# Attention in a mixture-of-experts kernel: reciprocals spread by VectorE and turned on TensorE, exchange blocks of 768 bytes, another order of the work

**Profile.** The page is one execution under the profiler, slowest core; times in us unless marked ns, Lnnn a source line. Parts: engine busy times, 40 slices in busy tenths (PEclk is TensorE's granted clock), DMA queues, the critical chain, the costliest instruction groups (busy, mean ns, idle before and its releaser), DMA issues. The chain is left out here.

```text
span 789.3 us, 15701 instructions
## 1 busy us (share of the span) xinstructions
PE 706.0 (89%) x4481; PEld 550.9 (70%) x4482; DVE 476.3 (60%) x1751; ACT 361.9 (46%) x1068; POOL 423.3 (54%) x506
## 2 busy tenths in 40 slices
PE   8889999669999999967899999997979878899998
PEld 5379956559999999844566666665656554689965
DVE  1824465672233232337778899999899846255557
ACT  3566612243222222145565655556556413777612
POOL 1177237425554852273749486969595635066640
PEclk9999999759999999997999999999999978999999
DMA  9746435339897783298977778787777863355547
GB/s 324 288 121 193 129 116 162 115 102 336 313 325 270 226 230 117 78 383 282 348 259 246 260 237 261 235 265 253 251 246 249 268 205 124 105 161 159 157 141 249
DMA packets 101036, 173.41 MB, mean 220 GB/s; under 512 B 10977, under 2 KB 77793, under 8 KB 99937
## 3 DMA queue, kind: packets, MB, share of 16 engines
q1 hardware_dynamic: 79392, 117.03, 44.8%
q0 software_dynamic: 10944, 30.03, 12.4%
q10 hardware_dynamic: 10624, 25.46, 9.3%
HBM read 111.86 MB, written 60.62 MB: 219 GB/s over the span
## 5 line engine op out<-in xcount | busy, mean ns | idle before, releaser
L2181 POOL TENSOR_TENSOR work<-work,region_ac 128x386 f32<-128x386 f32 x128 | 119.5, 942 | 66.6 <-ACT work L1693 29.7
L1706 ACT ACTIVATE work<-work 128x129 f32<-128x129 f32 (+1 forms) x256 | 114.1, 447 | 88.0 <-DVE work L1838 86.9
L1863 DVE STREAM_TRANSPOSE region_bd<-work 128x384 f32<-128x384 f32 x128 | 73.3, 572 | 14.5 <-DMA c_blocks<-region_bd 8.3
L1515 PE MATMUL psM<-region_ac,work 128*128 128x256 f32 x256 | 69.8, 398 | 10.6 <-DVE acc L1881 10.6
L1504 PE MATMUL psL<-region_bd,work 128*64 128x256 f32 (+1 forms) x512 | 57.9, 348 | 21.5 <-DMA region_bd<-c_blocks 20.0
L1477 PE MATMUL psY<-work,region_ac 128*128 128x256 f32 x256 | 71.9, 404 | 2.1 <-ACT work L1700 2.1
L1504 PEld LDWEIGHTS psL<-region_bd,work 128*64 128x64 f32 x512 | 32.5, 141 | 54.8 <-DMA region_bd<-c_blocks 31.4
L1367 POOL DMA_INDIRECT d_pairs<-work,home x47 | 46.3, 985 | 44.1 <-DVE home_f L1119 25.6
L1356 POOL DMA_INDIRECT b_pairs<-work,home x39 | 38.1, 977 | 50.2 <-DVE work L1063 47.1
L1037 ACT ACTIVATE work<-work 128x512 f32<-128x512 f32 x39 | 24.6, 630 | 86.5 <-DVE work L1056 86.5
L1515 PEld LDWEIGHTS psM<-region_ac,work 128*128 128x128 f32 x256 | 49.4, 197 | 20.3 <-DVE work L1872 13.2
(11 more groups left out here) (367 smaller groups left out, 1572.7 us busy)
## 6 DMA issues: line engine op xcount, KB each, us to landing
c_blocks<-region_bd SPq DMA_DIRECT2D x64, 512.0 KB
region_bd<-c_blocks SPq DMA_DIRECT2D x64, 512.0 KB, 4.8
region_bd<-in_b_w ACTq DMA_DIRECT2D x37, 512.0 KB, 5.7
work<-d_rows SPq DMA_DIRECT2D x47, 132.0 KB, 2.2
a_slots<-work SPq DMA_DIRECT2D x19, 256.0 KB, 3.3
region_bd<-in_b_w SPq DMA_DIRECT2D x1, 4096.0 KB, 15.1
region_bd<-in_d_w SPq DMA_DIRECT2D x1, 4096.0 KB, 19.7
work<-d_pairs SPq DMA_DIRECT2D x16, 256.0 KB, 4.3
```

The costliest lines, as they stand in the source:

```text
L1515: last = pe.matmul(psM[:, i * DIM:(i + 1) * DIM], c_oT[:, j % 2, i * P:(i + 1) * P], c_wo[:, j, :], start=(j == 0 and i == 0), stop=(j == ...
L1706: nc.scalar.activation(c_p[:, j % 2, o, a:z], c_sc[:, o, a:z], ACT.Exp, scale=-1.0, bias=c_min[:, o, i:i + 1], accum_out=c_sum[:, j % 2, o ...
L1863: nc.vector.transpose(out=c_x1[:, p % 2, :, (QT + 1) * o:(QT + 1) * (o + 1), :].rearrange("p b i q -> p i b q"), in_=c_p[:, j % 2, o, 1:1 ...
L2181: pool.tensor_tensor(c_bm[:, 2 * (j % 2) + o, :], c_mp, c_bias[:, 2 * j + o, :], ALU.subtract).then_inc(C.bm_ready, 1)
```

**Timings so far.**

| what | value |
|---|---|
| time, median of 3 runs | 795.98 us (793.9 to 796.94) |
| profiled execution: its own time | 791.01 us |
| its span | 789.3 us |
| mean granted TensorE clock | 0.952 |
| TensorE matmul busy | 706.0 us (89%) |
| TensorE weight load busy | 550.9 us (70%) |
| VectorE busy | 476.3 us (60%) |
| ScalarE busy | 361.9 us (46%) |
| GpSimd busy | 423.3 us (54%) |
| DMA, mean rate | 220 GB/s |
| value matmuls of attention (L1504), first and last start | 359.8 and 647.9 us |

**Reference program.**

```python
x = x + ffn(moe(x))
# attention with 16 heads of 64, one key/value head shared by all, one null key in front
xn = layernorm(x, g_in)
q = (xn @ Wq) * 64 ** -0.5                    # 16 heads
k, v = split(xn @ Wkv); k = [nk, k]; v = [nv, v]
sim = q @ k.T + [null_bias, bias[h]]          # causal, masked
attn = softmax(sim)                           # exp(sim - max) / sum
out = layernorm((attn @ v) @ Wo, g_out)
x = x + moe2(out)
```

**Modification.** The reciprocals of the sums no longer go through DRAM. VectorE spreads them over 64 columns for each head (`c_over`), TensorE turns them behind the queries of a later pair into the other half of the same PSUM bank, and ScalarE's copy of the queries takes both halves at once, 512 elements for a partition instead of 256. The copy's factor, -1/8, stays on them, so the values are scaled by -8 ahead of time. The pieces of the exchange shrink from eight blocks' rows to six, 768 bytes. In `dve_batch` the multiplication `dve_o` moves ahead of the second turn of the weights, layer norm work and dispatch steps move to other places, and in `act_batch` the copy of the turned rows for routing (`act_zT`) and the normalising of rows change their places.

```diff
@@ -27,7 +27,7 @@
...
 BLOCK = QT * P + P
-PIECE = (2 * BLOCK + SEQ) // 4
+PIECE = 2 * BLOCK // 4
 ORDER = (1, 0)
...
@@ -285,7 +286,8 @@
...
         d_wr = d_wr.rearrange("p (r n) -> p r n", r=DEEP * PAIR)
-        c_x1, c_x2 = carve(d_b2, [8 * PIECE, 8 * PIECE])
+        c_x1, c_x2, c_over, c_v = carve(d_b2, [8 * PIECE, 8 * PIECE, 3 * SEQ, 2 * QT * DH])
+        c_over = c_over.rearrange("p (r i o n) -> p r i o n", r=3, i=QT, o=2)
         d_b2 = d_b2.rearrange("p (e n) -> p e n", e=16)
...
@@ -1470,12 +1472,18 @@
...
-            if j == 0:
+            if j == 0 and b is not None:
                 pe.wait_ge(C.xnT_ready, 2 * b + 2)
             wait(pe, C.qr_ready, k)
-            for c in range(KD):
-                last = pe.matmul(psY[:, 0:SEQ], c_wq[:, c, j * P:(j + 1) * P], c_xnT[:, odd, c, :],
-                                 start=(c == 0), stop=(c == KD - 1))
+            if b is not None:
+                for c in range(KD):
+                    last = pe.matmul(psY[:, 0:SEQ], c_wq[:, c, j * P:(j + 1) * P], c_xnT[:, odd, c, :],
+                                     start=(c == 0), stop=(c == KD - 1))
+            r = k - LAG - 2
+            if r >= 0:
+                pe.wait_ge(C.rec_ready, r + 1)
+                for i in range(QT):
+                    last = pe.transpose(psY[:, SEQ + i * P:SEQ + (i + 1) * P], c_over[:, r % 3, i, :, :].rearrange("p o n -> p (o n)"), ident[:, :])
             last.then_inc(C.qr_mm, 1)
...
@@ -1498,7 +1506,7 @@
...
             wait(pe, C.o_ready, p)
-            weights = c_x2[:, p % 2, :, 0:2 * (QT + 1), :].rearrange("p a (o i) q -> p o i a q", o=2)
+            weights = c_x2[:, p % 2, :, :, :].rearrange("p a (o i) q -> p o i a q", o=2)
             for n, queries, blocks in ((0, slice(0, SEQ), slice(0, QT)), (1, slice(P, SEQ), slice(QT, QT + 1))):
...
@@ -1692,16 +1701,18 @@
...
-        def act_queries(act, k, j):
+        def act_queries(act, k, j, new):
             act.wait_ge(C.qr_mm, k + 1)
-            wait(act, C.s_mm, k - 1)
-            nc.scalar.mul(c_qr[:, j % 2, :], psY[:, 0:SEQ], -(float(DH) ** -0.5)).then_inc(C.qr_ready, 1)
+            wait(act, C.s_mm, min(k - 1, NPAIR * BATCH))
+            wait(act, C.o_ready, k - LAG - 3)
+            a, z = 0 if new else SEQ, 2 * SEQ if k >= LAG + 2 else SEQ
+            nc.scalar.mul(c_qr[:, j % 2, a:z], psY[:, a:z], -(float(DH) ** -0.5)).then_inc(C.qr_ready, 1)
...
             act.wait_ge(C.score_ready, 2 * p + ORDER.index(o) + 1)
-            wait(act, C.blocks_turned, 3 * (p - 2) + ORDER.index(o) + 1)
+            wait(act, C.blocks_turned, 2 * (p - 2) + ORDER.index(o) + 1)
             for i, (a, z) in enumerate(((0, KEYS0), (KEYS0, KEYS))):
...
@@ -1745,14 +1756,15 @@
...
                     act_exp(act, p + 1, j + 1, ORDER[0])
+                if j == 4 and not last:
+                    act_rowsT(act, b + 1, 1 - odd)
+                act_queries(act, p + 3, j + 3, not (last and j + 3 >= NPAIR))
+                if j == 2 and b >= 2:
+                    act_zT(act, b - 2)
+                if more:
+                    act_exp(act, p + 1, j + 1, ORDER[1])
                 if j == 3 and not last:
                     act_normal_rows(act, b + 1)
-                if j == 4 and not last:
-                    act_rowsT(act, b + 1, 1 - odd)
-                if not (last and j + 3 >= NPAIR):
-                    act_queries(act, p + 3, j + 3)
-                if more:
-                    act_exp(act, p + 1, j + 1, ORDER[1])
                 act_load_d(act, p)
...
@@ -1761,8 +1773,6 @@
...
                     act_out(act, b - 1)
-                if j == 2 and b >= 2:
-                    act_zT(act, b - 2)
                 if j == 7 and last:
...
@@ -1820,8 +1832,8 @@
...
             wait(dve, C.pv_mm, 8 * (b - 1))
-            nc.vector.scalar_tensor_tensor(out=c_v[:, b % 2, :, :], in0=values_x[:, :, 0:DH], scalar=1.0,
-                                           in1=nvb[:, :].unsqueeze(1).to_broadcast([P, QT, DH]), op0=ALU.mult, op1=ALU.subtract
+            nc.vector.scalar_tensor_tensor(out=c_v[:, b % 2, :, :], in0=values_x[:, :, 0:DH], scalar=-float(DH) ** 0.5,
+                                           in1=nvb[:, :].unsqueeze(1).to_broadcast([P, QT, DH]), op0=ALU.mult, op1=ALU.add
                                            ).then_inc(C.v_ready, 1)
...
@@ -1841,17 +1853,16 @@
...
             dve.wait_ge(C.p_ready, 4 * p + 4)
-            wait(dve, C.blocks_turned, 3 * p)
+            if p >= 1:
+                dve.wait_ge(C.rec_ready, p)
             nc.vector.reciprocal(c_rec, c_sum[:, j % 2, :, :].rearrange("p o i -> p i o")).then_inc(C.rec_done, 1)
...
             dve.wait_ge(C.rec_done, p + 1)
-            for i in range(QT):
-                last = nc.vector.transpose(out=c_x1[:, p % 2, :, 2 * (QT + 1) + i, :].rearrange("p b (o n) -> p b o n", o=2),
-                                           in_=c_rec[:, i, :].unsqueeze(1).unsqueeze(3).to_broadcast([P, 4, 2, 16]))
-            last.then_inc(C.blocks_turned, 1)
+            wait(dve, C.qr_mm, p + 3 if p >= 3 else 0)
+            nc.vector.tensor_copy(c_over[:, p % 3, :, :, :], c_rec.unsqueeze(3).to_broadcast([P, QT, 2, DH])).then_inc(C.rec_ready, 1)
...
@@ -1868,10 +1879,9 @@
...
             wait_dma(dve, C.blocks_loaded, 0, p)
+            dve.wait_ge(C.qr_ready, p + LAG + 3)
             wait(dve, C.wo_mm, p - 1)
-            nc.vector.tensor_tensor(c_oT[:, j % 2, :].rearrange("p (i a q) -> p i a q", i=QT, a=4),
-                                    psL[:, 0:SEQ].rearrange("p (i a q) -> p i a q", i=QT, a=4),
-                                    c_x2[:, p % 2, :, 2 * (QT + 1):, :].rearrange("p a i q -> p i a q"), ALU.mult).then_inc(C.o_ready, 1)
+            nc.vector.tensor_tensor(c_oT[:, p % 2, :], psL[:, 0:SEQ], c_qr[:, (j + LAG + 2) % 2, SEQ:2 * SEQ], ALU.mult).then_inc(C.o_ready, 1)
...
@@ -2063,17 +2073,15 @@
...
                 dve_place(dve, b - 3, psX)
-            if j == 2 and b >= 3:
                 dve_dest(dve, b - 3)
...
                 dve_counted(dve, b - 3)
-            if j == 4 and b >= 2:
+            if j == 5 and b >= 2:
                 dve_best(dve, b - 2, 0)
-            if j == 5 and b >= 2:
+            if j == (5 if last else 6) and b >= 2:
                 dve_onehot(dve, b - 2, 0)
-            if j == (5 if last else 6) and b >= 2:
+            if j == (5 if last else 7) and b >= 2:
                 dve_best(dve, b - 2, 1)
-            if j == (5 if last else 7) and b >= 2:
                 dve_onehot(dve, b - 2, 1)
...
@@ -2091,45 +2099,44 @@
...
                     dve_v(dve, b)
-                if j == 3 and not last:
-                    dve.wait_ge(C.row_step, 4 * b + 6)
-                    dve_row_moments(dve, b + 1)
-                    dve_row_variances(dve, b + 1)
                 if more:
...
                     dve_scores(dve, p + 1, j + 1, ORDER[0])
+                if s >= 0:
+                    dve_o(dve, s, s % NPAIR)
                 dve_blocks(dve, p, j, ORDER[1])
...
                 dve_recs(dve, p)
-                if s >= 0:
-                    dve_o(dve, s, s % NPAIR)
                 if j == 4 and not first:
                     dve_out_raw(dve, b - 1)
-
-                if j == 2 and not last:
-                    dve.wait_ge(B.combined, 2 * b + 4)
-                    dve_row_stats(dve, b + 1)
                 if j == 5 and not first:
...
                     dve_out_variances(dve, b - 1)
+                dve_dispatch(dve, b, j, last)
+                if j == 3 and not last:
+                    dve_row_shift(dve, b + 1)
                 if more:
                     dve_scores(dve, p + 1, j + 1, ORDER[1])
+                if j == 2 and not last:
+                    dve.wait_ge(B.combined, 2 * b + 4)
+                    dve_row_stats(dve, b + 1)
+                    dve.wait_ge(C.row_step, 4 * b + 6)
+                    dve_row_moments(dve, b + 1)
+                    dve_row_variances(dve, b + 1)
                 if j == 4 and not first:
...
                     dve_out_stats(dve, b - 1)
-                if j == 3 and not last:
-                    dve_row_shift(dve, b + 1)
                 if j == 5 and not first:
                     dve_out_shift(dve, b - 1)
-                dve_dispatch(dve, b, j, last)
...
                 nc.vector.tensor_copy(c_kT[:, a:a + 1], nk2[:, :]).then_inc(C.kT_fixed, 1)
-            dve.wait_ge(C.kT_fixed, 2)
+            nc.vector.tensor_scalar(nvb[:, :], nvb[:, :], float(DH) ** 0.5, None, ALU.mult).then_inc(C.kT_fixed, 1)
+            dve.wait_ge(C.kT_fixed, 3)
             dve.wait_ge(x_loaded, 16)
...
@@ -2263,6 +2270,8 @@
...
                         pool_pairs(pool, b + 1, h)
+                    if j == 3 and n == 0 and not last:
+                        pool_row_rstd(pool, b + 1)
                     if j == 4 and n == 0:
...
@@ -2276,8 +2285,6 @@
...
                         pool_dispatch(pool, b - 2, 2 * n + 1)
```

(30 more changed lines are left out.)

**Outcome.** The kernel now needs 1.2% more time.

The changed kernel takes 802.97 us (median of 10 runs, 800.17 to 805.63) against 791.79 us for the kernel before in the same comparison (10 runs). The ratio is 1.0124, with a 95% interval of 1.0091 to 1.0157: slower by 1.2%. The forecast was 792 us and a small gain.

What follows compares the result with a forecast made beforehand. TensorE, the fuller engine, was taken as the limit: 14 to 16 us won back against 14 to 16 added, plus 3 to 5 at the ends, about 4 us less. Predicted 792 us, range 779 to 807.

Steps and rivals of the forecast that it cites:

- estimated at 0.3 us: VectorE, each step: one new copy of 256 elements, put at 0.3 us from a 388 ns product of that size with PSUM.
- net 0.3 us less for each step, about 19 us: VectorE: loses two 290 ns block transposes and one pause, gets one copy; net about 19 us less.
- TensorE's shadow: Middle of attention: VectorE's saving of about 19 us was taken as hidden behind TensorE, the fuller engine.
- The amount of work added to TensorE: Two transposes add about 0.3 us to each of 64 steps: 18 to 21 us, 14 to 16 in the 48 shown.
- gains of 14 to 16 us in the middle of attention: TensorE's idle time won back from three waits, 14 to 16 us, against 14 to 16 us of added transposes.
- The waits that were to fall: TensorE's waits: output sums 9.6 us, to fall about half; loads 6.6 us, mostly gone; ScalarE's turned rows 4.0 us, gone.
- The gain at the two ends: Both ends, where late loads hold TensorE up longer: smaller blocks should win another 3 to 5 us.
- The way named for a slower result: TensorE's waits stay as early `dve_o` holds VectorE on late loads; transposes add on top: about 808 us; slower overall 0.29.

**Why the forecast of a small gain was wrong.**

The forecast was 792 us, four less than the 795.98 us known then; measured were 803 us. Over ten runs the kernel before took 791.8 us, so a gain of 0.5% was forecast and a loss of 1.2% came.

- **The main cause is the new copy on VectorE that spreads the reciprocals.** It was estimated at 0.3 us, from a product of the same size that took 388 ns. Its least time is indeed 0.29 us, but its mean over attention was 0.62 us and its longest 1.75 us: in 35 of 64 cases it waited for GpSimd. With the same values written by a reduction of a steady 0.42 us, and nothing else changed, the kernel took 788.5 us (0.9975 of the kernel before) instead of 803.0 us (1.0124), and the loss was gone. The step that failed is the term "net 0.3 us less for each step, about 19 us" of VectorE: the copies kept it busy for 39.7 us, the turns that they replaced for 32.3 us, so it got 7.4 us more. Even the reductions, 26.9 us, save only 5.4 of the 19 us.
- **VectorE's time was called hidden in TensorE's shadow; it was paid nearly in full.** The two engines were busy for 91.0 and 91.4 of 100 us before, and the fuller one was taken for the limit. Taking 12.8 us off VectorE gave 12 to 14 us. Making the two transposes of each of 64 steps twice on TensorE cost about 4 to 6 us (by the intervals nothing to 8), where the forecast charged 18 to 21 us for such a pair. The profiles in the table point the same way (the path is the way of the reciprocals with its smaller blocks, the order the places of the steps). In its last row TensorE was busy for 8.7 us more than before and VectorE for 6 us less, and the stage was 2.5 us shorter. Each engine still waited for the other in turn, VectorE 33.8 us for TensorE in the changed kernel, so neither alone is the limit.

| kernel, from the first product to the last (us) | VectorE busy | TensorE busy | length |
|---|---|---|---|
| before | 243.7 | 253.6 | 286.6 |
| new path, old order, copy | 246.0 | 269.2 | 291.9 |
| changed kernel (new path, new order, copy) | 257.2 | 270.4 | 299.7 |
| new path, new order, reduction | 243.6 | 266.0 | 288.4 |
| new path, old order, reduction | 237.6 | 262.3 | 284.1 |

- **The amount of work added to TensorE was a little under the forecast**: 18 to 21 us were forecast and its matmul time rose by 16.9 us. With the reduction it rose by 12.3 us in this stage, at a granted clock of 0.97 against 0.95 in the changed kernel. Its price was far under it, as said. The sum also charged it unevenly. Against gains of 14 to 16 us in the middle of attention it set the 14 to 16 us of the 48 steps there, but against the 3 to 5 us at the two ends it set nothing, although the other 16 steps had the remaining 4 to 5 us. By its own terms it should have come to about no change.
- **The waits that were to fall did fall**: for VectorE's reading of the output sums from 10.6 to 1.9 us, for loads from 11.3 to 4.1 us, for ScalarE's copy of turned rows from 4.0 us to none in the list. That did not pay here: VectorE had 13.5 us more to do between the first and the last product, and TensorE had a new wait of 15.6 us for the rows that ScalarE normalises. With that normalising put back in its old place, the 15.6 us became waits of 12.1 and 7.4 us for VectorE and the kernel took 803.9 us.
- **The gain at the two ends** was put at 3 to 5 us. At the start TensorE's wait for late loads fell from 8.7 to 7.2 us; at the other end the last sequence took 1.4 us more (32.0 against 30.6 us).
- **The way named for a slower result was VectorE's product of sums and reciprocals, which now comes earlier and is held up by late loads, at 808 us.** The time came near it, but not for that reason: VectorE's waits for the sums at this product grew from 9.4 to 12.7 us only. With the product early and blocks of 1024 bytes TensorE's wait for loads was 20.8 us in the profile of an execution 7 us above its median; with the smaller blocks it was 4.1 us.
- **The order was not priced at all, and it costs something too.** With the old path it gave a ratio of 1.0029 (1.0003 to 1.0055). In the new path with the copy, putting the old order back took the kernel from 803.0 us (1.0124) to 793.6 us (1.0025), which is most of the loss. With the reduction in place, the two orders differ by 0.4%: 787.6 us in the old one (0.9937) and 788.5 us in the new one (0.9975), with intervals that overlap. So the loss is the sum of copy and order against a gain of 0.6% of the path itself. The copy in place of the reduction cost 0.9% in the old order and 1.5% in the new one, the new order 0.4% without the copy and 1.0% with it. One part of the order's cost can be seen in the trace: an addition to the running counts, two operands in SBUF, took 578 ns in the mean where it had taken 184 ns. In its new place ten of twelve took 0.58 to 0.69 us, and each of these ended 0.02 to 0.03 us after an instruction of GpSimd. The parts of the order were not tried one by one.

What stays open: why the copy's waits cost 12 us in the new order and 7 us in the old, or whether they do, since the intervals of these differences overlap.

**What to carry to other kernels.**

When two engines are both nine tenths busy, the busy share doesn't tell which one's time is paid. A run with a little more or less work on each of them does: here 12.8 us off VectorE gave 12 to 14 us, and doubled transposes on TensorE cost 4 to 6 us. A VectorE copy from SBUF to SBUF beside a busy GpSimd is not priced by its size; look in the trace for the spread between the least and the longest time of instructions of that kind. A form that is slower alone but doesn't wait can be the faster one: here 0.42 us in place of 0.29 us. When two things were changed and each, put back alone, removes most of a loss, their costs are told as ranges and not as one share each.

**What the runs showed of the hardware.**

- A VectorE copy of 128x256 float values from SBUF to SBUF, its input repeated along the last axis, took 0.293 us at least and up to 1.75 us beside GpSimd. All 35 slow ones of 64 ended 0.15 to 0.16 us after an instruction of GpSimd did. Five that began during an indirect DMA of GpSimd outlasted the whole of the next instruction too, so having waited once didn't give them the next turn; the other 30 ended behind the first. With the old order two copies that began 0.14 and 0.17 us after the start of such a DMA didn't wait (0.29 us); in the changed kernel those that began at least 0.31 us after it did.
- A reduction over an axis of length one that writes the same values took 0.419 to 0.422 us in all 64 cases. The 32 by 32 turns of 128x384 and the small reciprocal (128x4) didn't show such waits either: 569 and 135 ns in the mean, as before with 572 and 136 ns.
- An addition on VectorE of two operands of 128x16 in SBUF took 0.15 to 0.24 us before and 0.58 to 0.69 us in ten of twelve cases after; these ten ended 0.02 to 0.03 us after an instruction of GpSimd did.
- A wait of 3.1 us of TensorE was followed by a stretch in which its granted clock was 0.57, and four matmuls of 256 columns took 1.67 instead of 1.03 us.
